# A recommender kernel on one core: a sixth field picked by TensorE, the last layers turned, first work reordered, spread ids padded

### What is the reference?

```python
e = stack([tbl_f[ids[:, f]] for f in range(26)], axis=1)      # 1024 x 26 x 32
x1 = einsum('bik,bjk,hij->bhk', e, e, W1) + b1                # h = 128
x2 = einsum('bik,bjk,hij->bhk', x1, e, W2) + b2               # h = 128
z = sum(concatenate([x1, x2], axis=1), axis=-1)               # 1024 x 256
h = maximum(concatenate([z, dense_ctx], axis=1) @ W_top1 + b_top1, 0)   # 272 -> 512
h = maximum(h @ W_top2 + b_top2, 0)                                     # 512 -> 256
y = h @ W_top3                                                          # 256 -> 1
```

### Which lines change?

Six fields are picked in place of five, so 20 are gathered per tile. The sixth field's picks go to a free part of `z_ps`, and TensorE waits for them to be added before it writes there. The second layer is computed with samples on the partitions (four matmuls of 256 columns in place of eight of 128), and the third layer is a multiply with accumulation on VectorE (`finish`); each tile's result is stored by itself. ScalarE rounds the tables, and it clears both block diagonals from a small pattern. For the first two tiles set w is transposed in the second half as before, for later ones ahead of the pairs of set a; VectorE fills its part of the block diagonal in every tile, from `xe`. The first picks stand ahead of slot 13 (17 before), and VectorE's first work has a new order. The spread ids have one word between the fields.

```diff
-FIELDS = (3, 5, 6, 8, 9, 10, 11, 12, 0, 1, 2, 4, 7) + tuple(range(NA, NF))
-PICKED = 5
+FIELDS = (3, 5, 6, 8, 9, 10, 12, 0, 1, 2, 4, 7, 11) + tuple(range(NA, NF))
+PICKED = 6
+BESIDE_H1 = 5
-PICK0_BEFORE = 17
+PICK0_BEFORE = 13
+ROUNDED_BEFORE = (1, 9)
...
-        ids_across = sb("ids_across", [P, PICKED, P], I32)
+        ids_across = sb("ids_across", [P, PICKED, P + 1], I32)
...
-                sp.dma_start(ids_across[:], picked_ids[t].partition_broadcast(P)).then_inc(across_in, 16)
+                sp.dma_start(ids_across[:, :, 0:P], picked_ids[t].partition_broadcast(P)).then_inc(across_in, 16)
...
+            def store_result(t):
+                sp.wait_ge(y_ready, t + 1)
+                sp.dma_start(out[bass.ds(t * P, P), :], y_sb[:, bass.ds(t, 1)]).then_inc(out_done, 16)
...
-            for t in range(NT):
+            move_products(0)
+            sp.wait_ge(fills, TILE1)
+            sp.dma_start(bt2_wt3, bt2_and_wt3.partition_broadcast(P)).then_inc(bt2_wt3_in, 16)
+            move_products(1)
+            for t in range(2, NT):
+                store_result(t - 2)
                 move_products(t, last=t == NT - 1)
...
-                        ids_across[0:CHUNK_ROWS].rearrange("p f s -> p (f s)"), row_of[0:CHUNK_ROWS, c:c + 1], None, ALU.is_equal)
+                        ids_across[0:CHUNK_ROWS, :, 0:P], row_of[0:CHUNK_ROWS, c:c + 1], None, ALU.is_equal)
...
-            split_tables()
+            subtract_part(0)
             dve.wait_ge(rows_ready, 1)
             choose(0)
+            subtract_part(1)
...
+            def fill_block_diagonal(t, par):
+                dve.wait_ge(xe_ready[1], t + 1)
+                dve.wait_ge(bd_cleared, 1 if isinstance(t, int) and t == 0 else 2)
+                for g in range(BD_BY_SCALAR, NG):
+                    last = nc.vector.tensor_copy(bd_part(par, 1, g), xe_part(1, g))
+                last.then_inc(bd_by_vector, 1)
...
             def form_pairs(x, t, par, last=False):
-                transpose_set(x, t, par)
+                first = isinstance(t, int) and t < 2
+                if x == 0:
+                    gathers_landed(0, t, par)
+                    dve.wait_ge(picked, t + 1)
+                    dve.wait_ge(bd_ready, t)
+                    dve.wait_ge(pairs_ready[1], t)
+                    transpose_set(0, t, par)
+                else:
+                    dve.wait_ge(pairs_ready[0], t + 1)
+                if first == (x == 1):
+                    gathers_landed(1, t, par)
+                    transpose_set(1, t, par)
+                transpose_own(x, t, par)
+                if first == (x == 1):
+                    fill_block_diagonal(t, par)
...
+            def finish(t):
+                dve.wait_ge(h2_done, t + 1)
+                dve.wait_ge(bt2_wt3_in, 16)
+                nc.vector.tensor_tensor(h2_sum, h2_ps[:, 0:H2], bt2_wt3[:, 0:H2], ALU.add).then_inc(h2_added, 1)
+                dve.wait_ge(h2_added, t + 1)
+                nc.vector.scalar_tensor_tensor(h2_sum, h2_sum, 0.0, bt2_wt3[:, H2:2 * H2], ALU.max, ALU.mult,
+                                               accum_out=y_sb[:, bass.ds(t, 1)]).then_inc(y_ready, 1)
...
-            fold_a()
+            split_dense_weights()
             add_parts(0, 0)
             form_pairs(0, 0, 0)
-            split_dense_weights()
+            fold_a()
+            choose(1)
+            split_dense()
             form_pairs(1, 0, 0)
-            choose(1)
             fold_v()
...
                     add_parts(t + u, u)
                     form_pairs(0, t + u, u)
                     form_pairs(1, t + u, u)
+                    finish(t + (u - 2))
...
+            round_tables(0)
+            act.wait_ge(empty_ready, 1)
+            clear_block_diagonal(0)
             for j in range(NF):
+                if j in ROUNDED_BEFORE:
+                    round_tables(ROUNDED_BEFORE.index(j) + 1)
...
-            act.wait_ge(ones_set, 2 * NG)
+            act.wait_ge(bd_cleared, 1)
             fill_block_diagonal(0, 0, 0)
-            fill_block_diagonal(1, 0, 0)
+            fill_block_diagonal(1, 0, 0, 0, BD_BY_SCALAR)
+            clear_block_diagonal(1)
...
-                        if not (isinstance(t, int) and t == 0):
-                            pe.wait_ge(bd_by_vector, t)
+                        pe.wait_ge(bd_by_vector, t + 1)
...
                 if not first:
                     layer2(t - 1)
+                if not last:
+                    pe.wait_ge(picked, t + 2)
                 interactions(t, 0)
-                if not first:
-                    layer3(t - 1)
                 interactions(t, 1)
```

More of the change, by code:

```diff
@@ L206, in emptied_s_at, with dlrm_kernel @@
     return fills_before(t) + m + 1
-def dlrm_kernel(nc, dense, ids, picked_ids, tables, small_tables, wt1, wt1_dense, wt2, columns, w1, w2, out):
+def dlrm_kernel(nc, dense, ids, picked_ids, tables, small_tables, wt1, wt1_dense, wt2, columns, bt2_and_wt3, w1, w2, out):
     DD, BATCH = dense.shape
@@ L241, in dlrm_kernel @@
         wt2_sb = sb("wt2_sb", [P, C1, H2])
-        columns_sb = sb("columns_sb", [P, C1 + C2 + C2 + 1])
+        columns_sb = sb("columns_sb", [P, C1 + 1])
         b2k = sb("b2k", [P, 1])
-        zero = sb("zero", [P, 1])
+        empty_bd = sb("empty_bd", [P, NJ, NG])
         row_ids = sb("row_ids", [P, CHUNKS], I32)
         row_of = sb("row_of", [P, CHUNKS])
-        ids_across = sb("ids_across", [P, PICKED, P], I32)
+        ids_across = sb("ids_across", [P, PICKED, P + 1], I32)
         chosen = sb("chosen", [P, CHUNKS, PICKED, P], BF16)
@@ L252, in dlrm_kernel @@
         h1_sb = sb("h1_sb", [P, C1, P])
-        h2_sb = sb("h2_sb", [P, C2, P])
-        bt1_sb, bt2_sb = columns_sb[:, 0:C1], columns_sb[:, C1:C1 + C2]
-        wt3_sb, b2_sb = columns_sb[:, C1 + C2:C1 + 2 * C2], columns_sb[:, C1 + 2 * C2:C1 + 2 * C2 + 1]
+        bt1_sb, b2_sb = columns_sb[:, 0:C1], columns_sb[:, C1:C1 + 1]
         v = sb("v", [P, NF * VS])
-        y_sb = v[0:1, 0:BATCH]
+        bt2_wt3, h2_sum, y_sb = v[:, 0:2 * H2], v[:, 2 * H2:3 * H2], v[:, 3 * H2:3 * H2 + NT]
         wt1d = sb("wt1d", [P, H1], F32R)
@@ L268, in dlrm_kernel @@
         tables_sb = staged[:, 0:PICKED * CHUNKS * K]
-        whole = tables_sb[0:CHUNK_ROWS].rearrange("p (f c k) -> p f c k", c=CHUNKS, k=K)
+        whole = tables_sb[0:CHUNK_ROWS].rearrange("p (f c k) -> p c f k", c=CHUNKS, k=K)
         ring = [psum(f"ring{i}") for i in range(RING)]
@@ L284, in dlrm_kernel @@
         ident_ready = sem("ident_ready")
-        cleared_vec = sem("cleared_vec")
-        ones_set = sem("ones_set")
+        empty_cleared, empty_ready = sem("empty_cleared"), sem("empty_ready")
         ids_ready = [sem(f"ids_ready{i}") for i in range(2)]
@@ L293, in dlrm_kernel @@
         split_hi, split_rest = sem("split_hi"), sem("split_rest")
-        small_ready = sem("small_ready")
         chosen_ready = sem("chosen_ready")
@@ L297, in dlrm_kernel @@
         picked = sem("picked")
-        zero_ready, bd_cleared = sem("zero_ready"), sem("bd_cleared")
+        bd_cleared = sem("bd_cleared")
         w1_folded = sem("w1_folded")
@@ L316, in dlrm_kernel @@
         h1_done, h1_ready = sem("h1_done"), sem("h1_ready")
-        h2_done, h2_ready = sem("h2_done"), sem("h2_ready")
+        h2_done = sem("h2_done")
         packed_of_a, packed_of_w = sem("packed_of_a"), sem("packed_of_w")
@@ L321, in dlrm_kernel @@
         last_h1_done, last_h1_out = sem("last_h1_done"), sem("last_h1_out")
-        last_h2_out = sem("last_h2_out")
-        y_done, y_ready = sem("y_done"), sem("y_ready")
+        bt2_wt3_in = sem("bt2_wt3_in")
+        h2_added, y_ready = sem("h2_added"), sem("y_ready")
         out_done = sem("out_done")
@@ L343, in weight_part @@
             return vt[0:rows, b:b + m, :], ring_of(n)[0:rows, 0:m * P].rearrange("r (j h) -> r j h", h=P)
-        y_part = h2_ps[0:1, C2 * P:C2 * P + P]
-        last_h2_ps = (h2_ps, h1_ps)
         def bd_part(par, x, g):
@@ L357, in xe_part, with small_part, picked_parts @@
             return xe[K * g:K * g + K, :, XE0[x]:XE0[x] + SETS[x]]
+        def small_part(i):
+            return small[0:CHUNK_ROWS, :, :, i, :]
+        def picked_parts(f0, f1):
+            n = (f1 - f0) * PARTS * K
+            if f0 < BESIDE_H1:
+                return h1_ps[:, f0 * PARTS * K:f0 * PARTS * K + n]
+            c = 2 * P + (f0 - BESIDE_H1) * PARTS * K
+            return z_ps[:, c:c + n]
         def own_fields(x):
@@ L421, in move_products @@
                 move_first_order(t, 7, NW)
-            for t in range(NT):
+            move_products(0)
[4 more added lines that the diff above has]
+                store_result(t - 2)
                 move_products(t, last=t == NT - 1)
-            sp.wait_ge(y_ready, NT)
-            sp.dma_start(out.rearrange("b o -> o b"), y_sb).then_inc(out_done, 16)
-            sp.wait_ge(out_done, 16)
+            for t in range(NT - 2, NT):
+                store_result(t)
```

(106 more changed lines are left out.)

### Where does the old version spend its time?

How to read it: one execution, slowest core, us unless ns; L and a number is a source line. 1 busy time by engine, 2 the same in 40 slices (tenths; PEclk the granted TensorE clock), 3 DMA queues, 4 the chain that set the end, 5 groups by cost and what they waited for, 6 DMA issues and landing times. The chain is left out here.

```text
span 263.3 us, 6079 instructions
## 1 busy us (share of the span) xinstructions
PE 234.1 (89%) x2277; PEld 220.1 (84%) x2277; DVE 172.3 (65%) x392; ACT 157.5 (60%) x293; POOL 169.6 (64%) x175
## 2 busy tenths in 40 slices
PE   0799608977999999998999999989999999999986
PEld 0456308976999899998999899979998999899985
DVE  7976989999890789078906991599259915950000
ACT  5366873739657465747674766476647664766313
POOL 2787777787777777777777777777777777100000
PEclk9999965999999999999999999999999999999999
DMA  7942100213312330233123312321332123002200
GB/s 255 358 170 59 15 12 14 48 36 61 67 24 59 71 67 15 68 68 71 12 68 66 68 14 67 66 67 15 68 65 63 18 67 62 18 2 54 55 8 1
DMA packets 16337, 16.21 MB, mean 62 GB/s; under 512 B 5577, under 2 KB 13801, under 8 KB 16194
## 3 DMA queue, kind: packets, MB, share of 16 engines
q1 hardware_dynamic: 9746, 11.82, 16.1%
q0 software_dynamic: 5376, 2.76, 8.0%
q10 hardware_dynamic: 1200, 1.43, 1.6%
HBM read 10.03 MB, written 0.00 MB: 38 GB/s over the span
## 5 line engine op out<-in xcount | busy, mean ns | idle before, releaser
L445 POOL DMA_INDIRECT emb<-in_tbl,ids_now x168 | 168.8, 1005 | 54.9 <-issue 50.9
L865 PE MATMUL ring<-bd,pairs 128*91 128x108 f32 (+1 forms) x1024 | 100.1, 260 | 13.3 <-issue 10.0
L865 PEld LDWEIGHTS ring<-bd,pairs 128*91 128x91 f32 (+1 forms) x1024 | 98.0, 168 | 14.9 <-issue 14.8
L722 ACT ACTIVATE prod<-ring 91x432 f32<-91x432 f32 (+1 forms) x128 | 67.4, 529 | 30.3 <-PE ring L865 29.8
L576 DVE TENSOR_TENSOR pairs<-own,xe 128x896 f32<-128x896 f32 (+1 forms) x64 | 54.1, 913 | 0.3
L722 ACT ACTIVATE bd<-xe 32x416 f32<-32x416 f32 x50 | 48.3, 966 | 9.5 <-DVE xe L554 7.9
L879 PE MATMUL z_ps<-prod,vt 128*128 128x128 f32 x416 | 49.7, 277 | 1.9 <-DMA extra_sb<-prod 1.1
L879 PEld LDWEIGHTS z_ps<-prod,vt 128*128 128x128 f32 x416 | 47.6, 192 | 3.8 <-issue 2.2
L509 DVE TENSOR_REDUCE emb<-h_ps 128x160 f32<-128x480 f32 x8 | 5.2, 656 | 51.1 <-PE h_ps L904 43.2
L501 DVE TENSOR_SCALAR chosen<-ids_across,row_of 125x640 bf16<-125x640 int32 x64 | 31.7, 566 | 0.0
L1027 PE MATMUL ring<-w1s,w2t 128*128 128x365 f32 x52 | 19.8, 539 | 8.9 <-DVE w1s L530 8.4
(11 more groups left out here) (68 smaller groups left out, 158.3 us busy)
## 6 DMA issues: line engine op xcount, KB each, us to landing
emb<-in_tbl,ids_now POOLq DMA_INDIRECT x168
ids_across<-in_picked_ids SPq DMA_DIRECT2D x8, 320.0 KB, 3.7
extra_sb<-prod SPq DMA_DIRECT2D x24, 78.0 KB
prod<-prod SPq DMA_DIRECT2D x8, 175.5 KB
w2t<-in_L_rec_W SPq DMA_DIRECT2D x1, 1216.0 KB, 10.5
cross_sb<-prod SPq DMA_DIRECT2D x72, 6.5 KB
prod<-prod SPq DMA_DIRECT2D x8, 143.0 KB
wt_sb<-in_W_top SPq DMA_DIRECT2D x2, 512.0 KB, 12.6
```

The costliest lines, as they stand in the source:

```text
L445: pool.indirect_dma_start(out=emb[par][:, K * f:K * f + K], out_offset=None, in_=tables[f][:, :], in_offset=bass.IndirectOffsetOnAxis(ap=i ...
L722: return nc.scalar.activation(dst, src, ACT.Copy)
L865: mm = pe.matmul(tile_bank(t, m)[0:ROWS[x], u * NJ * NG:(u + 1) * NJ * NG], pairs[:, s, ROW0[x]:ROW0[x] + ROWS[x]], bd[par][:, s].rearrang ...
```

### What were the times without the change?

| | before |
|---|---|
| median of three runs | 265.74 us (265.55 to 272.39) |
| profiled execution, its own time | 265.31 us |
| span of its profile | 263.3 us |
| PE (TensorE matmul) busy | 234.1 us, 89% |
| DVE (VectorE) busy | 172.3 us, 65% |
| ACT (ScalarE) busy | 157.5 us, 60% |
| POOL (GpSimd) busy | 169.6 us, 64% |
| longest idle time of PE before an instruction | 10.0 us, before the first products |
| mean granted TensorE clock | 0.981 |

### What did the forecast say?

Two chains were taken to set the time: the one to the first products at 40.37 us and a once-per-tile loop. 265.74 + 0 (start) - 2 (first tile) - 0.3 + 1.5 (loop) gave about 265 us, range 257 to 275.

### What happened to the run time?

The kernel now needs 18.3% more time.

The changed kernel takes 314.62 us in the median of four runs (313.94 to 322.96) against 265.84 us before: ratio 1.183, 95% interval 1.180 to 1.186. It is slower by some 49 us.

What follows compares the result with a forecast made beforehand.

Steps and rivals of the forecast that it cites:

- The loop: Once per tile: store, spread landing (3.7, 6/5 of the bytes), compare 4.9, pick; about 26.9 us against 26.64, +1.5 over five.
- The end: After the last tiles, up to the end of the kernel: claimed even, no change in time.
- The strongest other side: Compare on padded ids, in start and loop: 7 us in place of 4.9, 6 x 2.4, about 279 us; no separate chance.
- The start: Up to the first products: sum of picks at about 21, then 19.5 us for 15.5; products stay near 40.4, +0.
- the splits that were to leave this stretch: VectorE between the sum of the picks and the first products: two splits were to leave; no separate size given.
- The first tile: Rest of the first tile after its first products: about 2 us shorter, as fold and compare are then done.
- A gain inside a tile: Block diagonal filled before the first pairs: 0.75 us wait goes, transpose and fill come ahead; roughly 0.3 us gained.

### Why was the prediction wrong?

The main cause is the store of a tile's 128 results, one 4-byte word from each partition, which stands in the sync queue ahead of the DMA that spreads the next tile's ids over the partitions (the spread). With nothing else to do, such a store takes 6.9 to 8.0 us until it has landed, and it holds up the transfers behind it: the compare that needs the ids starts 8.2 to 13.8 us after the spread's issue instead of 3.7 to 5.3. Since the pick and the next tile's pairs hang on that compare, each of five tiles takes 34.6 us instead of 26.6. With a store in the same place but of one 512-byte row (biases in place of the results, whose turning into a row is left out) the kernel took 271.45 us; with the spread issued ahead of the store, 271.02 us; with the stores moved behind the loop and the wait for the result kept, 275.44 us; as changed, 314.62 us; before the change, 265.6 to 265.8.

- The loop. The prediction said that the spread now stands behind a store that VectorE finishes just before the compare, and that this closes a loop of 26.9 us per tile. The loop was there. Its size came from a landing of 3.7 us times 6/5, about 4.4, read from a trace in which nothing slow stood ahead of the spread. This is the step that failed: behind the store the landing took 8.2 to 13.8 us, and the loop 34.6 us. The rest of the forecast loop, 26.9 less 4.4, is 22.5 us; measured from compare to compare without the landing it is 21.6 to 23.4 us where the wait stayed and the stores were moved behind the loop (tiles of 26.6 us, near the forecast), and 23.9 to 24.5 in the changed kernel. The loop was put at 0.3 us more per tile than before and cost 8. (26.9 against 26.64 is 1.3 us for five tiles and not 1.5; that changes nothing.)
- The end. It was called even. The last store alone took 8.0 us of waiting in the profile of the changed kernel, where the old one, a single row of 4 KB, took 1.0; in the form of a row of 512 bytes the wait was 0.8 us, and from tile 7 to the end it took 34.0 us in place of 43.7. That is the same mis-sized store once more, outside the loop.
- The strongest other side was a slower compare on padded ids, 7 us in place of 4.9, and 279 us. The direction came true for another reason: one compare takes 615 ns with the padding and 612 without, and a tile's eight take 4.3 to 5.2 us. Without the padding the kernel still took 312.48 us. (Its price counts 2.4 us a time, where 7 less 4.9 is 2.1, which gives 278 us.)
- The start. The estimate of the sum of the picks at 21 us was right (21.47), the first products came at 42.2 us instead of 40.4: the stretch between, put at 19.5 us, took 20.7 to 20.8 in five of the six kernels with the new first work and 18.9 in the sixth, the one with the stores at the end and the wait kept. In those five VectorE waited 2.25 to 2.42 us for the second set's gathers, in the sixth 0.47. In all six one gather that began at 30.4 to 30.8 us took 4.6 to 4.9 us, beside a compare of 4.3 us, where in the kernel before none ahead of the first products took over 2.1; no run tested whether that is the cause, and it doesn't tell the sixth from the others. Of the splits that were to leave this stretch, that of the dense inputs (1.22 us) still stands in it, at 35.26 us.
- The first tile, forecast 2 us shorter, was not: tile 1's products start between 71.3 and 77.0 us in the six kernels with the new first work, against 70.7 before, that is 30.2 to 34.8 us behind the first products, against 30.3. Tile 2 is 3.2 to 6.8 us late in them: the second set is transposed ahead of the first set's pairs from that tile on, and there VectorE waits for gathers with the pairs still to form: 4.33 us at 95.03 us in the run with neither wait nor store in the loop, where the kernel before had formed those pairs from 90.10 us on and waited 0.34 us at 93.82. That is read from the traces and was not isolated.
- A gain inside a tile, put at 0.3 us for the whole kernel, shows in one trace: without wait and store in the loop the tiles took 25.7 us against 26.6. There it is eaten by the start (tile 2 is 4.9 us late) and the last store (39.0 us from tile 7 to the end against 32.8); that kernel's four times lie between 265.16 and 273.43 us, too far apart to call it faster or slower.

A second effect makes the stalls dearer. Behind the 10.21 us in which TensorE waited at one pick, 40 matmuls of the pick took 3.38 us where before they took 1.86; TensorE had stood still from 150.9 us on, and the granted clock was 1.00 up to 155 us and 0.50 of full speed from 156 to 164.5, the lower of its two levels (1.2 of 2.4 GHz). These 1.5 us are most of what the rest of the loop took over the 22.5 us of the forecast.

The Trainium skill, DMA: Bandwidth & Descriptors, section Specifications, says that transfers reach line rate from 512 bytes on and that smaller ones are done as read-modify-write. The trace agrees in direction, with 4-byte words waiting 6.9 to 8.0 us and one row of 512 bytes 0.8; no run shows a read-modify-write. The same page, section Queues, rings and completion order, says that descriptors of a ring are consumed in order and that a DMA's semaphore write lands only after every earlier write of that DMA engine. By that rule alone the spread's signal would be late while its bytes could pass. Two of the five rounds look so: in the third some 413 KB moved within four microseconds of the issue, and the compare started 9.6 us after it. In the two longest the bytes themselves came late, in the second round 7 to 14 GB/s for nine microseconds and then 178, and this rule doesn't say so.

What stays open: whether it is the number of pieces, their size or how they are shared out among the DMA engines that makes the store slow, since 128 words and one row differ in more than one of these and none was tested apart; why the spread's bytes are held in some rounds and only its end in others; and what the remaining 2% (271.45 against 265.60 us) with the row store consists of. In the profile of that kernel 4.7 us of it lie ahead of tile 2, 5.5 in the five tiles and 1.2 behind the start of tile 7; how much of that belongs to the gathers was not isolated.

### What carries over to other kernels?

A DMA's time to landing belongs to the queue in which it was measured; before another DMA is put in front of it, ask what that one costs until it has landed, and not only what its issue costs. A small result that lies one word per partition is a bad store: gather it into a row first (what that costs was not measured here), keep it behind whatever the next tile waits for, or store it once. And when a queue gets a new wait, go once round the loop from that wait through the consumer and back, with each landing sized from the form of the transfer.

### What did the hardware show?

- A store of 128 words of 4 bytes from 128 partitions took 6.9 to 8.0 us of waiting until it had landed, with nothing else to do; 512 bytes as one row took 0.8 us. The words themselves were soon on their way: the last store's packets all began within 0.2 us, and the landing came 7 us later with the DMA engines idle (share 0.00).
- The DMA behind such a store in the same queue was held with it (its compare started 8.2 to 13.8 us after the issue instead of 3.7 to 5.3). The gathers of GpSimd's queue were held as well: after 100 us, 38 of their 1555 DMA packets in the changed kernel took over 1 us, one of them 8.3, and behind one store none began for 6.6 us; with the store as a row none took over 0.5 us.
- One word of padding between rows of 128 int32 changed neither the compare (615 against 612 ns) nor, where no store stood directly ahead, the landing (median 3.7 us for 384 KB in padded rows, with the spread issued ahead of the store, and 3.7 us for 320 KB in unpadded rows before).
